# First attention block: values kept at 32 channels, four key blocks side by side in TensorE's columns

### Which function is being tuned?

```python
def _L0_attn_ref(inputs, Wq, Wk, Wvdown, Wvup):      # Wvdown [128, 32], Wvup [32, 128]
    Q = inputs @ Wq
    K = inputs @ Wk
    score = jnp.einsum('bqd,bkd->bqk', Q, K)
    score = score / jnp.sqrt(jnp.float32(D))
    causal = jnp.tril(jnp.ones((N, N), dtype=bool))
    score = jnp.where(causal, score, 0.0)
    score = jnp.where(score != 0, score, NEG_FILL)
    attn = jax.nn.softmax(score, axis=-1)
    V = inputs @ (Wvdown @ Wvup)
    return attn @ V
...
h = _layernorm(x, axis=-1) * (1 + ca) + sa
x = x + ga * _L0_attn_ref(h, L0_attn_Wq, L0_attn_Wk, L0_attn_Wvdown, L0_attn_Wvup)
h = _layernorm(x, axis=-1) * (1 + cb) + sb
x = x + gb * _L0_ffn_ref(h, L0_ffn_Wg, L0_ffn_bg, L0_ffn_We, L0_ffn_be)
...
```

### What does the change do?

The values keep the 32 channels of Wvdown. The product of a query tile is turned round: the values are the weights (32 columns), the transposed probabilities move, and term j of the tile goes to column group j mod 4, so that up to four partial sums of 32 channels stand in the 128 partitions of the bank. ScalarE copies them to SBUF (low). A new stage, up, for four query tiles at a time, multiplies them with Wvup times the gate, stacked four times, which adds the partial sums and goes back to 128 channels. The row sums no longer come from a column of ones: the exponential accumulates them on ScalarE, and GpSimd adds the part of the keys beyond the mask, for which ScalarE takes one small exponential per half. The table of steps is laid out anew for the changed stages.

```diff
+def terms(i):
+    return [*range(i + 1), *([None] if i < T - 1 else [])]
...
         if n >= 3:
-            out += ([(0, ("times_v_a", n - 3))] if n - 3 >= SPLIT_FROM else []) + [(1, ("times_v", n - 3))]
+            out += [(0, ("times_v", n - 3))] + ([(2, ("up", n // 7))] if n - 3 in (3, T - 1) else [])
         if 1 <= n < T + 1:
-            out += [(1, ("exp0", n - 1))]
+            out += [(1, ("exp0", n - 1))] + ([(0, ("sums0", n // 5))] if n in (4, T) else [])
...
-              "times_v": "dve", "wg": "dve", ...
+              "times_v": "act", "up": "dve", "wg": "dve", ...
...
-FRONT_FROM, WEIGHTS_FROM, BACK_FROM, LOAD_BEFORE = -201, 90, 132, 11
-SWITCH, LIGHT = 0.9, 4.8
+FRONT_FROM, WEIGHTS_FROM, BACK_FROM, LOAD_BEFORE = -200, 90, 132, 11
+SWITCH, LIGHT = 0.9, 5.1
...
 (TensorE)
-        def v0_stage(b, half):
-            four(v, lambda j: hT0[:, (4 * half + j) * P:(4 * half + j + 1) * P], wv0b[:, :])
+        def v0_stage(b):
+            for t in range(T):
+                m = tiled(v[:, t * D0:(t + 1) * D0], hT0[:, t * P:(t + 1) * P], wvd[:, :], True, True)
...
-        def times_v_a(b, i):
-            for k in range((i + 1) // 2):
-                tiled(o, p0T_of(b, i)[0][:, k + 1, :], v0[:, k, :], k == 0, False)
-        def times_v(b, i):
-            for k in range((i + 1) // 2, i + 1):
-                m = tiled(o, pT[:, k + 1, :], v0[:, k, :], k == 0, i == T - 1 and k == i)
-            if i < T - 1:
-                m = tiled(o, pT[:, 0, :], v0_later[:, i, :], False, True)
+        def times_v(b, i):
+            o, pT, some = empty(("times_v", b, i)), p0T_of(b, i)[0], terms(i)
+            for j, k in enumerate(some):
+                q = COLUMN_TILE * (j % 4)
+                weight, moving = (v0_later[:, i, :], pT[:, 0, :]) if k is None else (v0[:, k, :], pT[:, k + 1, :])
+                m = e.matmul(o[q:q + COLUMN_TILE, 0:P], weight, moving, start=j < 4, stop=j + 4 >= len(some))
             m.then_inc(S["side_filled"], 1)
+        def up(b, half):
+            emptied("times_v", b, 4 * half + 3)
+            four(v, lambda j: low[:, 4 * half + j, :], wvub[:, :])
...
 (ScalarE)
+        def times_v(b, i):
+            v, rows = filled("times_v", b, i), COLUMN_TILE * min(4, len(terms(i)))
+            e.copy(low[0:rows, i, :], v[0:rows, 0:P]).then_inc(S["side_act"], 1)
...
-            e.copy(v0[:, halves(half)[0], 0:C], four(v)).then_inc(S["side_act"], 1)
+            e.copy(v0[:, :, :].rearrange("p t d -> p (t d)"), v[:, 0:T * D0]).then_inc(S["side_act"], 1)
...
-            e.activation(s[:, start:P + n], s[:, start:P + n], ACT.Exp, bias=nm0[:, i:i + 1]).then_inc(S["p0"], 1)
+            e.activation(s[:, start:P + n], s[:, start:P + n], ACT.Exp, bias=nm0[:, i:i + 1], accum_out=acc0[:, i:i + 1]).then_inc(S["p0"], 1)
+            if i % 4 == 3:
+                e.activation(e0[:, tiles], nm0[:, tiles], ACT.Exp, bias=neg[:, :]).then_inc(S[f"sums0_{i // 4}"], 1)
...
 (VectorE)
-        def times_v(b, i):
-            o, x = filled("times_v", b, i), xs[b % 4]
-            after(e.reciprocal(rs0[:, i:i + 1], o[:, C:C + 1]))
-            e.scalar_tensor_tensor(x[:, i, :], o[:, 0:C], rs0[:, i:i + 1], x[:, i, :], ALU.mult, ALU.add).then_inc(S["side_dve"], 1)
+        def up(b, half):
+            after(e.reciprocal(rs0[:, tiles], rs0[:, tiles]))
+            for j in range(4):
+                t = 4 * half + j
+                m = e.scalar_tensor_tensor(x[:, t, :], o[:, j, :], rs0[:, t:t + 1], x[:, t, :], ALU.mult, ALU.add)
+            m.then_inc(S["side_dve"], 1)
...
 (GpSimd)
-            e.tensor_tensor(wv0b[:, :], wv0[:, :], gates[b % 3][:, 0, :], op=ALU.mult).then_inc(S["wv0b"], 1)
+            e.tensor_tensor(wvub[:, :], wvu[:, :], gates[b % 3][:, 0, :], op=ALU.mult).then_inc(S["up_weights"], 1)
+        def sums0(b, half):
+            after(e.tensor_tensor(rs0[:, tiles], e0[:, tiles], beyond[:, tiles], op=ALU.mult))
+            e.tensor_tensor(rs0[:, tiles], rs0[:, tiles], acc0[:, tiles], op=ALU.add).then_inc(S[f"over_sums0_{half}"], 1)
```

More of the change, by code:

```diff
@@ L62, in blocks @@
     return [some[c:c + 4] for c in range(0, len(some), 4)]
+def terms(i):
+    return [*range(i + 1), *([None] if i < T - 1 else [])]
 def front_line():
-    out = [(0, ("stats", 0, 0, 0)), (1, ("stats", 0, 0, 1)), (3, ("stats", 0, 1, 0)), (0, ("stats", 0, 1, 1)),
-           (0, ("apply", 0, 0)), (2, ("apply", 0, 1)), (1, ("channels", 0, 0)), (1, ("g0", 0)), (3, ("channels", 0, 1)),
-           (1, ("g0", 1)), (1, ("gates",)), (1, ("v0", 0)), (0, ("v0", 1)), (0, ("later",))]
+    out = [(0, ("stats", 0, 0, 0)), (1, ("stats", 0, 0, 1)), (1, ("stats", 0, 1, 0)), (1, ("stats", 0, 1, 1)),
+           (0, ("apply", 0, 0)), (2, ("apply", 0, 1)), (2, ("channels", 0, 0)), (1, ("g0", 0)), (1, ("channels", 0, 1)),
+           (1, ("g0", 1)), (1, ("v0",)), (0, ("later",)), (1, ("gates",))]
     for n in range(T + 3):
@@ L88, in half_line @@
     first = 4 * half
[L89 to L92, removed]
+    out = [(0, ("stats", 1, half, 0)), (1, ("stats", 1, half, 1)), (2, ("apply", 1, half)), (3, ("channels", 1, half)),
+           (2, ("wg", half)), (1, ("top", half, 0)), (1, ("top", half, 1)), (1, ("index", half, 0)), (1, ("index", half, 1)),
+           (0, ("gating", half, 0)), (2, ("onehot", half)), (0, ("gating", half, 1)), (3, ("onehotT", half)), (1, ("over_gating", half)),
+           (0, ("masks_out", half)), (3, ("masks_load", half)), (6, ("hm", first)), (2, ("hm", first + 1)), (1, ("moe_a", first))]
     for t in range(first, first + 4):
-        out += [(2, ("moe_a", t))] if t > first else []
-        out += [(1, ("moe", t))] + ([(0, ("hm", t + 2))] if t < first + 2 else [])
+        out += [(3, ("moe_a", t))] if t > first else []
+        out += [(1, ("moe", t))] + ([(1, ("hm", t + 2))] if t < first + 2 else [])
     out += [(1, ("residual", half)), (2, ("stats", 2, half, 0)), (1, ("stats", 2, half, 1)), (1, ("apply", 2, half)), (3, ("channels", 2, half))]
@@ L102 @@
 WEIGHTS_LINE = [(0, ("load_w12",)), (5, ("wout",)), (0, ("w2T",)), (2, ("wff_a",)), (1, ("wff",)), (1, ("x_bias",))]
[L103 to L106, removed]
+BACK_LINE = [(0, ("sums_load",)), (6, ("sums",)), (2, ("sums_out",)), (3, ("sums_in",)), (5, ("numerators", 0)), (1, ("numerators", 1)),
+             (2, ("wout_mm", 0)), (3, ("wout_mm", 1)), (1, ("stats_b", 0, 0)), (1, ("stats_b", 0, 1)), (1, ("stats_b", 1, 0)),
+             (2, ("apply_b", 0)), (1, ("stats_b", 1, 1)), (1, ("apply_b", 1)), (1, ("x_wff",)), (3, ("channels_b", 0)), (2, ("ffn", 0)),
+             (1, ("channels_b", 1)), (2, ("ffn", 1))]
@@ L167, in lay_out @@
     for half in range(HALVES):
-        put(half_line(half), 0, at["times_v", 0, 4 * half + 3] + 2)
+        put(half_line(half), 0, at["up", 0, half] + 1)
     return at
@@ L174 @@
         "over_gating": 0.5, "masks_out": 0.1, "masks_load": 2.2, "hm": 1.2, "moe_a": 0.6, "moe": 0.6, "residual": 1.5, "qk1": 1.2, "parts": 0.6,
-        "v1": 1.0, "gates": 1.5, "g0": 1.5, "v0": 1.5, "later": 1.0, "scores": 0.8, "softmax": 1.2, "exp0": 0.9, "transpose_p": 0.9, "times_v_a": 0.5, "times_v": 1.0}
+        "v1": 1.0, "gates": 1.5, "g0": 1.5, "v0": 1.5, "later": 1.0, "scores": 0.8, "softmax": 1.2, "exp0": 0.9, "sums0": 0.0, "transpose_p": 0.9, "times_v": 1.0, "up": 1.6}
 AFTER_MASKS = 3.0
@@ L189, in alone_times @@
         times[stage] = 12.0 + 2 * n
-    times.update({("v0", 0, 0): TILES_FROM + 2.2, ("v0", 0, 1): TILES_FROM + 3.7, ("later", 0): TILES_FROM + 5.5})
+    times.update({("v0", 0): TILES_FROM + 2.2, ("later", 0): TILES_FROM + 3.5})
     for i in range(T):
@@ L207, in pace @@
         return t
-    end = max(pace(half_line(half), 0, times["times_v", 0, 4 * half + 3]) for half in range(HALVES))
+    end = max(pace(half_line(half), 0, times["up", 0, half]) for half in range(HALVES))
     pace(front_line(), 1, SECOND_FROM, SECOND_PACE)
     for half in range(HALVES):
-        pace(half_line(half), 1, times["times_v", 1, 4 * half + 3], SECOND_PACE)
+        pace(half_line(half), 1, times["up", 1, half], SECOND_PACE)
     at = lay_out()
@@ L238, in side_work @@
     name, *at = stage
-    if name.startswith("times_v"):
-        return pieces(stage), True
+    if name == "times_v":
+        return (len(terms(at[1])) + 3) // 4, True
+    if name == "v0":
+        return 2, True
     if name == "scores":
@@ L342 @@
 in_c in_first in_rest in_x0 in_x1 in_x2 in_x3 be3_in
-c_exp c_silu c_transposed cT mod_mm0 mod_mm1 mod gate_mm gate w0_transposed wvdT wv0_mm wv0 wqkT a0_mm a0 w_transposed wT1 b1T
-half_ready zero_rows v0_ones v1_ones pv_zero be_split operands_set ident_bf
+c_exp c_silu c_transposed cT mod_mm0 mod_mm1 mod gate_mm gate w0_transposed wqkT a0_mm a0 w_transposed wT1 b1T
+half_ready zero_rows low_zero v1_ones pv_zero be_split operands_set ident_bf
 side_filled side_act side_dve
```

(88 more changed lines are left out.)

45 lines of the change are left out of this document (16 added, 29 removed).

### What does the profiler show before the change?

One profiled execution on the slowest core, in us unless ns is written; L12 is line 12 of the kernel. 1 busy time (PEld: TensorE's weight loads), 2 busy tenths in 40 slices (PEclk: granted clock), 3 DMA queues, 4 the chain that ended last, 5 costly groups with the idle time before them and its releaser, 6 DMA issues.

```text
span 1858.0 us, 57291 instructions
## 1 busy us (share of the span) xinstructions
PE 1696.8 (91%) x24606; PEld 688.4 (37%) x24606; DVE 1514.8 (82%) x2339; ACT 1376.3 (74%) x1826; POOL 732.0 (39%) x1141
## 2 busy tenths in 40 slices
PE   6756899999999999999999999998999999998994
PEld 3532334333433344343434344333433343222222
DVE  6648987889878987889878898889878898898942
ACT  3422687887788777887888777887878777887882
POOL 3321245425654246434563156532663345202011
PEclk9977999999999999999999999999999999999996
DMA  2130111202320221202311122102211112202001
GB/s 67 49 98 21 37 55 42 68 23 66 97 63 27 61 68 57 65 16 71 102 47 34 50 65 73 64 23 71 82 38 51 36 54 84 67 24 62 28 17 41
DMA packets 97325, 100.46 MB, mean 54 GB/s; under 512 B 11088, under 2 KB 81456, under 8 KB 97072
## 3 DMA queue, kind: packets, MB, share of 16 engines
q1 hardware_dynamic: 95332, 95.03, 17.1%
q10 hardware_dynamic: 1740, 1.77, 0.3%
HBM read 61.25 MB, written 34.73 MB: 52 GB/s over the span
## 4 chain that ended last, share of the span: by engine, by line
PE 65%; DVE 15%; ACT 9%; POOL 6%; issue 4%; DMA 1%; SPq 1%; ACTq 0%; POOLq 0%; DVEq 0%
PE pv_psum L777 19%; PE side_psum L540 18%; PE buffer L761 12%; PE buffer L751 9%; DVE row_max L1213 8%; ACT p L964 4%; PE side_psum L629 2%; PE buffer L540 2%; PE side_psum L598 1%; POOL xn_f L1247 1%; POOL sm_f L1241 1%; DVE st_f L1011 1%; POOL v_later L1298 1%; ACT o_sb L970 1%; DVE mv_f L1014 1%
## 5 line engine op out<-in xcount | busy, mean ns | idle before, releaser
L1213 DVE TENSOR_REDUCE row_max<-buffer 128x2 f32<-128x1024 f32 x1024 | 1236.2, 1219 | 186.6 <-PE buffer L751 176.7
L964 ACT ACTIVATE p<-buffer 128x1024 f32<-128x1024 f32 x1024 | 1044.7, 1025 | 219.4 <-PE buffer L761 203.7
L777 PE MATMUL pv_psum<-p,v 128*9 128x256 f32 x8192 | 589.6, 381 | 5.5 <-ACT o_sb L970 4.5
L761 PE MATMUL buffer<-q_ops,k_ops 51*128 51x512 bf16 x2048 | 399.7, 387 | 26.7 <-DVE row_max L1213 26.3
L751 PE MATMUL buffer<-k_ops,q_ops 48*128 48x512 bf16 x2048 | 395.1, 384 | 21.0 <-ACT p L964 8.0
L777 PEld LDWEIGHTS pv_psum<-p,v 128*9 128x9 f32 x8192 | 146.5, 89 | 330.6 <-issue 259.9
L761 PEld LDWEIGHTS buffer<-q_ops,k_ops 51*128 51x128 bf16 x2048 | 98.1, 92 | 390.6 <-issue 238.8
L1347 POOL TENSOR_SCALAR nm_parts<-nm 128x16 bf16<-128x16 f32 x64 | 13.2, 206 | 337.5 <-DVE nm L1162 337.0
L751 PEld LDWEIGHTS buffer<-k_ops,q_ops 48*128 48x128 bf16 x2048 | 99.3, 94 | 102.6 <-ACT p L964 72.2
L1334 POOL TENSOR_TENSOR hm<-masks,hT_f 128x1024 f32<-128x1024 bf16 x56 | 119.7, 2149 | 25.4 <-PE side_psum L540 14.5
L1311 POOL TENSOR_TENSOR s<-s,consts 128x128 f32<-128x128 f32 x60 | 27.5, 458 | 251.2 <-ACT s L879 251.2
(11 more groups left out here) (259 smaller groups left out, 1667.3 us busy)
## 6 DMA issues: line engine op xcount, KB each, us to landing
masks<-masks_rows SPq DMA_DIRECT2D x16, 1024.0 KB, 5.6
q_ops<-products SPq DMA_DIRECT2D x128, 96.0 KB
k_ops<-products SPq DMA_DIRECT2D x126, 96.0 KB
products<-q_parts SPq DMA_DIRECT2D x16, 384.0 KB, 2.6
products<-k_parts SPq DMA_DIRECT2D x14, 384.0 KB, 2.8
attention<-o_sb SPq DMA_DIRECT2D x256, 18.0 KB
x<-in_L_attn_inputs SPq DMA_DIRECT2D x8, 512.0 KB, 4.2
products<-q_parts SPq DMA_DIRECT2D x16, 256.0 KB, 3.0
```

What stands on the lines that cost most here:

```text
L761: m = e.matmul(buffer[:, hh, :], k_ops[rows_of(hh, K_EXP), slot, of, kb * P:(kb + 1) * P], q_ops[rows_of(hh, K_EXP), slot, of, halves(half ...
L777: m = e.matmul(pv_psum[q:q + VW, half * QUARTER:(half + 1) * QUARTER], v1[b % 2][:, kb, 2 * hp + hh, :], p_sb[n % KEPT][:, hh, part * QUAR ...
L964: e.activation(p_sb[n % KEPT][:, :, :], unit("exp", n)[0][:, :, :], ACT.Exp).then_inc(S["exp_done"], 1)
L1213: e.tensor_reduce(mx[pair % 2][:, :, i, half], unit("max", n)[0][:, :, :], axis=AX.X, op=ALU.max).then_inc(S["max_done"], 1)
```

### What were the times without the change?

| | |
|---|---|
| median of 3 runs | 1860.21 us (1858.93 to 1862.03) |
| the profiled execution | 1859.33 us, span 1858.0 us |
| TensorE busy | 1696.8 us (91%) |
| VectorE busy | 1514.8 us (82%) |
| ScalarE busy | 1376.3 us (74%) |
| GpSimd busy | 732.0 us (39%) |
| chain that ended last | TensorE 65%, VectorE 15%, ScalarE 9%, GpSimd 6% |

### What was predicted before the run?

TensorE was taken to bound the kernel where the change acts: 6.7 us less per batch, 54 us for eight, two thirds of it, 36 us, taken as time saved, giving 1824 us, range 1802 to 1848.

### What happened to the run time?

The edit saved 1.7% of the run time.

The changed kernel took 1828.18 us (median of 4 runs, 1825.97 to 1829.32), the kernel before 1859.57 us beside it: ratio 0.9828, 95% interval 0.9811 to 0.9845, 31.4 us faster. The prediction was 1824 us, range 1802 to 1848.

What follows compares the result with a forecast made beforehand.

Steps and rivals of the forecast that it cites:

- The main cause: Where a later batch's first block runs beside the second block's attention, TensorE is busy 40 of 40 us and bounds the kernel.
- The price on TensorE: First block's values per batch: TensorE goes from 14.7 to 8.0 us, 6.7 us less.
- ScalarE and VectorE: Per batch, copies, accumulation and small exponentials give ScalarE 2 to 3 us more; fewer reciprocals save VectorE 1 us.
- What part comes back: Two thirds of TensorE's 54 us saved become time, 36 us; part returns as waits for ScalarE and VectorE.
- The prediction's waits for both engines: In stretches TensorE bounds, ScalarE at 84% and VectorE at 88% return part of the saving as waits; no separate size.
- eight equal batches: TensorE's 6.7 us less per batch gives 54 us for eight, all in stretches that TensorE bounds.
- the first batch gains little: At the start, the first batch runs alone and its tail passes one more copy and matmul; no size given.
- The rival in the prediction: Copies delay ScalarE's large exponentials; TensorE waits 1 us more per tile than saved, 64 tiles, near 1875 us; slower: 0.06.

### Why was the prediction right in its size and partly wrong in its sum?

A stretch is here the 128 units of one batch in the second block's pipeline, counted from 0; the start is all that lies ahead of the first. The first block's value products of a batch run two stretches ahead, so those of batches 0 and 1 lie in the start.

**The main cause holds.** The prediction said that TensorE fills the stretches where the first block's value products run, and that doing less there saves time. TensorE's work on the values fell from 13.96 to 7.17 us per batch, and a stretch in the middle from 212.9 to 208.7 us. With only TensorE's work put back, by extra matmuls in the other column groups (14.0 us per batch), the changed kernel took 1864.15 us: 36.0 us more, and 4.5 us more than the kernel before beside it (1859.63 us). With only TensorE's work taken from the kernel before (key blocks left out, 6.64 us per batch less), that kernel took 1832.80 us, 26.8 us less. So the measured 31.4 us come from TensorE's removed work, which these two runs put at 27 to 36 us; the rest of the change together, the sums and copies on ScalarE, fewer reciprocals and the new spacing, gains nothing without it. Neither run had its steps laid out for the altered work; whether that is why the two differ is not shown.

**The price on TensorE.** The prediction had 6.7 us less per batch: products 12.6 to 3.8, projection at most 2.1 before and after, new projection 2.1. Measured, 6.79: products 11.82 to 4.26, projection 2.14 to 0.77, new projection 2.14. The total is close because single terms were off in both directions. The products were taken as 13 rounds of four matmuls at 0.29 us, the mean price of eight records in the kernel before, whose runs of records are longer. But a tile now has only one or two rounds, and at its end a record of 0.27 us that nothing of the tile covers: the first tile's 4 records take 0.39 us, the last tile's 16 records 0.62 us. Eight such ends are 2.2 of the 4.26 us. The projection came far under its bound: its 64 records move 32 columns where they moved 128, and one lasts 198 ns instead of 274.

The Trainium skill, "TensorEngine Tiling (Array Packing)", section Tiling Modes, says that column tiles of 32 work independently and take weights and matmuls in parallel. The trace agrees, for different moving data in each column group too: 16 records of the changed kernel's last tile, with eight different blocks moving, take 0.62 us, as do 16 records of the kernel before, where four column groups share one moving block. Its section Performance Considerations adds that tiling does not speed up the emptying of PSUM. Here that is the eight copies of low, 2.15 us of ScalarE per batch.

**ScalarE and VectorE.** The prediction gave ScalarE 2 to 3 us more per batch; measured, 170.94 to 172.48, 1.54 us, less than that. VectorE was to lose 1 us; it lost 182.78 - 181.44 = 1.34 us.

**What part comes back.** The prediction took two thirds of TensorE's saving as time, because ScalarE and VectorE stood at 84% and 88% there. In stretches 1 to 5 it was 4.3 of 6.79 us, 63%. But the time tends to follow TensorE's total busy time, which fell by less than the values' part did: by 5.25 us, 205.01 to 199.76, for 4.3 us of time. With the work put back it rose by 6.71 us for 5.6 us of time, and with key blocks left out it fell by 5.51 us for 4.2. That is 76% to 83% in all three. The rest is idle time: 212.90 - 205.01 = 7.89 us before, 208.60 - 199.76 = 8.84 us after. The prediction's waits for both engines came back in part: TensorE's waits for ScalarE's exponentials grew from 0.9 to 1.6 us in this stretch, and waits of 0.7 us each for three other outputs of ScalarE are the next longest, while those for VectorE's row maxima fell from 3.4 to 1.5 us. Yet over the 20 us in which the products end VectorE is now the full engine, 19.65 us of 20, with TensorE at 17.60 and its named waits there, 2.1 us, all for VectorE.

**The step that failed: eight equal batches.** The sum multiplied by eight, 54 us, and said that all of it lies where TensorE is the limit. It does not. Against the changed kernel, the kernel with the work put back was 5.6 us longer in each of stretches 1 to 5 (batches 3 to 7), 4.6 us in stretch 0 (batch 2), and only 2.4 us in the start, for batches 0 and 1 together; there TensorE was busy for 133.4 of the first 200 us of the kernel before. With 1.1 us in the last stretch that makes 36.1 us. The run with key blocks left out agrees that batches are not equal: there the same parts gave 4.1 to 4.3, 1.5 and 2.2 us. So if the first of these runs is taken as the measure, the forecast of 36 us for the removed work came out by luck: five batches paid over 80% instead of two thirds, two paid under a fifth. The prediction did say that the first batch gains little, but did not take it from the sum.

**The step that was missing: the rest of the change.** The prediction gave the new spacing of other stages no term. The kernel with the work put back has that spacing and all else that is new, with the old amount of value products on TensorE. Against the kernel before it was 4.4 us longer in the start, 5.3 us in stretch 0 and 1.2 to 1.4 us in each of stretches 1 to 5, where TensorE was 1.5 us busier; it was 6.2 and 3.1 us shorter in stretches 6 and 7. In sum that is 7.1 us longer, and 36.1 - 7.1 is 29.0 us, close to the 30.0 us between the spans. Each of these is from one trace.

The gain in stretch 7 is shown to be spacing: with the gaps of the back stages (and LIGHT) alone in the kernel before, it fell from 160.8 to 156.8 us, as a stop of TensorE of 2.2 us and a fall of its clock behind it were gone; the whole kernel took 1857.60 us, 2.0 us less. That of stretch 6, 191.0 to 184.8 us, is not those gaps, with which it stayed at 191.1 us, and only in small part those of the expert stages, with the old ones of which the changed kernel had 186.0 us. The first block of the last batch ends earlier in the changed kernel and so leaves this stretch, where VectorE's busy time fell from 169.4 to 164.8 us; that this is the reason is inferred.

**The rival in the prediction.** It said that the copies would delay the large exponentials and cost 1 us per tile more than is saved, 1875 us in all. That number does not follow: 64 tiles at 1 us net would be 1924 us, and 1870 us if the 54 us saved are still to come off. TensorE's wait for p (ScalarE's exponentials) ahead of the next scores rose from 8.0 to 12.1 us in the whole span: it exists, but at 4.1 us and not 64.

**A condition that was not seen.** With the old gaps of the expert and back stages (and the old LIGHT) the changed kernel took 1900.13 us, 40 us more than the kernel before. Its first block ends earlier, so that later stages meet other work: TensorE waited for GpSimd's normalized rows 15.3 and 14.4 us, where the changed kernel waits 0.5 us, and behind these stops its clock fell. With the back stages' new gaps it took 1862.42 us, and only with those of the expert stages too 1828.18 us. TensorE's saved work was worth 31 us only in a schedule that keeps GpSimd's results ahead of it.

### What carries over to other kernels?

Price a change on the full engine by the stretch in which it lies, and count the stretches: of 6.83 us of work per batch, 5.6 us came back as time where TensorE is full, and about 1.2 us at the start, where it is not. When a stage becomes shorter in a kernel with a fixed table of steps, what stands behind it can move, so ask which other engine's results it will now meet; the same change was 31 us faster or 40 us slower by the spacing of other stages alone. To tell removed work from a new schedule, put the work back into columns that nobody reads, and compare stretch by stretch: the totals hide gains and losses that cancel.

### What did the runs show of the hardware?

A short stop of TensorE can cost more than the stop. In the changed kernel with the old gaps it waited 2.54 us for GpSimd, and behind that its granted clock was at 0.58 of full speed on average over 3 us, that is, mostly at the lower of its two levels, 1.2 GHz. The timeline of TensorE (start, us, instruction) and the window show it:

```profile
903.76 0.62 PE L777 MATMUL pv_psum<-p,v 128*9 128x256 f32 x8
906.92 0.30 PE L597 MATMUL side_psum<-consts,xn_b 128*128 128x128 f32 x1 [2.54 <-POOL xn_b L1264]
```

```profile
908.46 1.90 PE L542 MATMUL side_psum<-wff,hT_b 128*32 128x128 f32 x32
...
915.08 1.06 PE L542 MATMUL side_psum<-wff,hT_b 128*32 128x128 f32 x32
```

```profile
908.00:911.00 3.00, 3.00 (x46) 1.72 (x44) 1.23 (x1) 1.28 (x3) 2.74 (x6) 0.58 0.12 36
```

32 such records took 1.90 us behind the stop and 1.06 us later. Not every such stop does it. In the changed kernel with the old gaps of the expert stages alone, TensorE stopped six times for 2.75 us, once in each of stretches 0 to 5, and the 10 us from each stop on (the granted clock is the third number from the end) show a fall of the clock behind four of them:

```profile
306.00:316.00 10.00, 7.25 (x120) 2.56 (x120) 4.01 (x4) 5.06 (x7) 4.18 (x12) 0.83 0.37 122
520.50:530.50 10.00, 7.25 (x121) 2.54 (x120) 4.00 (x4) 5.14 (x7) 4.16 (x12) 0.83 0.35 118
735.00:745.00 10.00, 7.25 (x140) 2.67 (x136) 4.87 (x5) 6.55 (x10) 5.44 (x17) 1.00 0.37 125
948.00:958.00 10.00, 7.26 (x120) 2.58 (x120) 3.98 (x4) 5.03 (x7) 4.14 (x12) 0.83 0.36 119
1162.40:1172.40 10.00, 7.25 (x120) 2.58 (x120) 3.95 (x4) 5.10 (x7) 4.12 (x12) 0.83 0.36 119
1376.80:1386.80 10.00, 7.25 (x139) 2.71 (x139) 4.87 (x5) 6.55 (x10) 5.45 (x17) 1.00 0.36 120
```

The middle stretches with such a fall took 214.3 to 214.6 us, the two without 212.7 and 212.8 us: a fall cost some 1.7 us on top of the stop. In the changed kernel with the old gaps and the splitting of the queries and keys moved, one execution of four had a mean clock of 0.970 and took 1871.93 us; the others had 0.953 to 0.956 and took 1890.93 to 1892.42 us.
